# Decoder layer on eight cores: TensorE's order of work within a pair of heads of the cross attention

## The chip, the cores and the metric

The kernel runs on the 8 cores of one Trainium2 chip. Each core computes 4 of the 32 batch elements by itself. The time is the device time in microseconds of the slowest core. Before the change it is 506.9 us, the median of three runs (506.45 to 509.09).

## The reference

One layer of a decoder: a gated linear attention over x, a cross attention of x with a context, and a mixture of experts, each followed by the addition of its input and a layer norm. The change is in the cross attention. Its core, for each element b with 256 rows, 16 heads of 64:

```
k, v = split(context @ w_kv);  q = x @ w_q
dots = einsum('bhid,bhjd->bhij', q, k) * scale
attn = softmax(dots)
out  = einsum('bhij,bhjd->bhid', attn, v)
out  = relu(out @ w_out1) @ w_out2      # then normalised, times gamma
```

What follows it on each row is the routing: logits against 8 experts, softmax, the best two.

## The kernel before, in words

The three parts run one after the other on each core; the first ends at about 124 us of the span, the cross attention fills the time up to about 360, the experts the rest. In the cross attention each of the four elements (n = 0 to 3) goes through `step(n)` (line 1224 for TensorE, 1314 for ScalarE, 1569 for VectorE). Every engine has its own program, a fixed order written out by hand, and the engines are joined by counting semaphores. Nothing is planned at run time: an instruction that waits holds all that stands behind it on its engine.

The heads are worked in 8 pairs (p = 0 to 7), two heads of 64 in the 128 partitions. For a pair:

- `score_pair` (line 1117), TensorE: eight matmuls, the scores of both heads for both halves of the rows, into one of two score buffers (by p % 2). It waits until the exponentials of pair p-2 have been taken.
- `maxima` (1358), VectorE: the row maxima of the pair's scores, made into the bias of the exponential.
- `exponentials` (1298), ScalarE: four activations with the row sums.
- `reciprocals` (1365), VectorE: one over the row sums.
- GpSimd multiplies the exponentials by them (line 1051), four instructions, and signals `normal`.
- `probabilities_transposed` (1137), TensorE: waits for `normal`; eight transposes, as two units `t{p},0` and `t{p},1`. ScalarE copies the first from PSUM (line 1296), VectorE the second (1356).
- `weigh_values` (1149), TensorE: waits for these copies; eight matmuls against the values, unit `o{p}`, copied by ScalarE.

All results of TensorE but the scores are "units", which pass through a ring of four PSUM banks in the order of the list ORDER (built by `start_units` and `end_units`, 877 and 883). The unit k waits until the unit k-4 has been copied out (`bank`, 1073). The list has `t{p},0`, `t{p},1`, a unit of the next element, `o{p-1}`, a routing unit; the scores are not in it.

TensorE's step begins with the values (four units), with the scores of pair 2 between them; those of pairs 0 and 1 were made at the end of the step before. In the loop over pairs, the iteration p transposes pair p, makes the scores of pair p+3 (for p up to 4), works on a unit of the next element (`ahead`: "c", the transposed context, at p = 4; "k0", "k1", "k2", keys, at 5, 6, 7; none in the last element), weighs the values of pair p-1, and takes a unit of the routing of the element before (`routed`: "g" transposed rows at p = 1, "l" logits at 2, "r" ranks at 4; none in element 0).

VectorE's order in its iteration p is:

```
if 0 < p < PAIRS - 3: reciprocals(n, p + 1)
copy_unit(n, f"t{p},0"); copy_unit(n, f"t{p},1")
if p + 3 < PAIRS: maxima(n, p + 3)
if PAIRS - 4 <= p < PAIRS - 2: reciprocals(n, p + 2)
```

and behind that, for n > 0, the routing: `route_logits` (1438) at p = 2, `route_choice` (1449) at 3, `route_blocks` (1467) at 4, `route_slots` (1488) at 5. The reciprocal of pair 2 stands before the copies of p = 1, that of pair 4 before those of p = 3, that of pair 5 before those of p = 4, that of pair 6 behind the maxima of pair 7.

ScalarE's order in its iteration p is: the copy of `t{p},0`, the exponentials of pair p+2, the copy of the next element's unit, the copy of `o{p-1}`, the copy of a routing unit, and at p = 3 the routing's exponential (1308).

After the loop come `weigh_values` of pair 7, keys "k3", the transposed rows "x", the projection of the heads (`project_heads`, 1161), queries, the output projection and the queries and first scores of the next element.

Of the kernel before, what the change touches and what calls it, by code (L numbers as in the profile page):

```python
# [840 lines left out]
def cross_attention_pass(nc, block, sems, shared, weights, router, experts, x, context, gamma, x_out, finish_before, before):  # L841
# [11 lines left out]
    PAIRS = INNER // P  # L853
# [17 lines left out]
    def ahead(n, p):  # L871
        return AHEAD_AT.get(p) if n < B - 1 else None

    def routed(n, p):
        return ROUTED_AT.get(p) if n > 0 else None
# [38 lines left out]
    with ExitStack() as ctx:  # L914
# [153 lines left out]
        def _(pe):  # L1068
# [4 lines left out]
            def bank(n, unit):  # L1073

                if number(n, unit) >= 4:
                    pe.wait_ge(*drained_at(*ORDER[number(n, unit) - 4]))
                return unit_bank(n, unit)

            def drained(n, unit):

                pe.wait_ge(*drained_at(n, unit))

            def transposed(n, unit, src, loaded):

                pe.wait_ge(loaded, (0 if n is None else n + 1) * 16 + 17)
                to = bank(n, unit)
                for kt in range(KT):
                    for tt in range(TT):
                        mm = nc.tensor.transpose(to[:, kt * T + tt * P:kt * T + tt * P + P],  # L1089
                                                 src[:, tt, kt * P:kt * P + P], ident[:])  # L1090
                mm.then_inc(unit_ready, 1)

            def keys_or_queries(n, unit):

                w, src = (wkv, cT) if unit[0] == "k" else (wq, xT)
                if n is None:
                    weights.wait_for(pe, unit[0])
                to = bank(n, unit)
                for m in range(2):
                    p = 2 * int(unit[1]) + m  # L1100
                    for kt in range(KT):
                        mm = multiply(nc, to[:, m * T:m * T + T], w[:, kt, p * P:p * P + P], src[:, kt, :],
                                      kt == 0, kt == KT - 1)
                mm.then_inc(unit_ready, 1)

            def values(n, u):

                if n == 0:
                    weights.wait_for(pe, "v")
                to = bank(n, f"v{u}")  # L1110
                st, half = divmod(u, 2)
                for kt in range(KT):
                    mm = multiply(nc, to[:, :], cT[:, kt, st * P:st * P + P],
                                  wkv[:, kt, INNER + half * 512:INNER + half * 512 + 512], kt == 0, kt == KT - 1)
                mm.then_inc(unit_ready, 1)

            def score_pair(e, p):


                pe.wait_ge(exp_made, e * PAIRS + p + 1)  # L1120
                for tt in range(TT):
                    for j in range(2):
                        rows = slice(DH * j, DH * j + DH)
                        mm = nc.tensor.matmul(score[:, 2 * (p % 2) + j, tt, :], qT[rows, p, tt * P:tt * P + P], kT[rows, p, :],  # L1124
                                              start=True, stop=True, tile_position=(DH * j, 0), skip_group_check=True)
                mm.then_inc(scores, 1)

            def queries(n, e):

                keys_or_queries(n, "q1")  # L1130
                drained(n, "q0")
                score_pair(e, 0)
                keys_or_queries(n, "q2")
                score_pair(e, 1)
                keys_or_queries(n, "q3")

            def probabilities_transposed(n, p):

                pe.wait_ge(normal, n * PAIRS + p + 2)
                for tt in range(TT):  # L1140
                    to = bank(n, f"t{p},{tt}")
                    for j in range(2):
                        for st in range(TT):
                            m = 2 * j + st
                            mm = nc.tensor.transpose(to[:, m * P:m * P + P], E[:, p % 4, j, tt, st * P:st * P + P],  # L1145
                                                     ident[:])
                    mm.then_inc(unit_ready, 1)

            def weigh_values(n, p):

                drained(n, f"t{p},0")
                drained(n, f"t{p},1")
                to = bank(n, f"o{p}")
                for st in range(TT):
                    for j in range(2):
                        heads = slice(DH * j, DH * j + DH)
                        mm = nc.tensor.matmul(to[heads, 0:T], V[:, st, p, j, :], PT[:, p % 2, 2 * j + st, :], start=st == 0,  # L1157
                                              stop=st == TT - 1, tile_position=(0, DH * j), skip_group_check=True)
                mm.then_inc(unit_ready, 1)

            def project_heads(n):
                if n == 0:
                    weights.wait_for(pe, "h")
                    weights.wait_for(pe, "z")
                drained(n, f"o{PAIRS - 1}")
                to = bank(n, "h")
                for m in range(KT):
                    for p in range(PAIRS):
                        mm = multiply(nc, to[:, m * T:m * T + T], w1[:, p, m * P:m * P + P], oT[:, p, :], p == 0, p == PAIRS - 1)
                mm.then_inc(unit_ready, 1)  # L1170

            def project_out(n):
                drained(n, "h")
                to = bank(n, "z")
                for tt in range(TT):
                    for kt in range(KT):
                        mm = multiply(nc, to[:, tt * D:tt * D + D], hT[:, kt, tt * P:tt * P + P], w2[:, kt, :],
                                      kt == 0, kt == KT - 1)
                mm.then_inc(unit_ready, 1)
# [36 lines left out]
            def route(m, unit):  # L1216
                if unit == "g":
                    rows_transposed(m, m - 1)
                elif unit == "l":
                    gate(m)  # L1220
                else:
                    ranks(m, m - 1)

            def step(n):
                last = n == B - 1
                for u in range(4):
                    values(n, u)
                    if u == 1:
                        score_pair(n, 2)
                for p in range(PAIRS):  # L1230
                    probabilities_transposed(n, p)
                    if p + 3 < PAIRS:
                        score_pair(n, p + 3)
                    if ahead(n, p) == "c":
                        transposed(n, "c", c_in, c_loaded)
                    elif ahead(n, p):
                        drained(n, "c")
                        keys_or_queries(n, ahead(n, p))
                    if p >= 1:
                        weigh_values(n, p - 1)  # L1240
                    if routed(n, p):
                        route(n, routed(n, p))
                weigh_values(n, PAIRS - 1)
                if last:
                    project_heads(n)
                    project_out(n)
                    return
                keys_or_queries(n, "k3")
                transposed(n, "x", x_in, x_loaded)
                project_heads(n)  # L1250
                drained(n, "x")
                keys_or_queries(n, "q0")
                project_out(n)
                queries(n, n + 1)
# [9 lines left out]
            for i in range(B - 1):  # L1264
                step(i)
            step(B - 1)
            for unit in ROUTING:
                last_element[f"pe_{unit}"] = lambda unit=unit: route(B, unit)
# [968 lines left out]
```

## Time and profile before

| | |
|---|---|
| median of three runs | 506.9 us |
| lowest, highest | 506.45, 509.09 us |
| the profiled execution | 503.96 us |
| its span, slowest core (core 4) | 502.1 us |
| spans of the eight cores | 495.5 to 502.1 us |
| TensorE busy, core 4 | 437.4 us (87%) |
| VectorE, ScalarE, GpSimd busy | 263.7, 192.0, 160.4 us |

The span goes from the first to the last instruction of a core. Times in rows count from its start. PE is TensorE's matmuls, PEld its weight loads, DVE VectorE, ACT ScalarE, POOL GpSimd; L1145 is line 1145 of the kernel. In the loop over pairs, TensorE's groups are known by their lines: L1145 the transposes of the probabilities, L1124 the scores, L1157 the weighed values, L1187, L1198, L1209 and L1211 the routing, L1089 transposed inputs, L50 all matrix products made by `multiply`. An idle time is the time in which an engine had nothing running before the instruction, with who released it behind the arrow. PEclk is the granted clock of TensorE as a share of full speed.

### The profile page before, as it was taken

The page shows a single profiled execution, that of the slowest core. Times are in us where ns is not written, and L with a number is a line of the kernel's source. Part 1 is how long each engine was busy: PE and PEld are TensorE (multiplying, and loading weights), DVE is VectorE, ACT ScalarE, POOL GpSimd, SP SyncE. Part 2 cuts the span into 40 slices and gives each one's busy share as a digit, 9 for nine tenths or more (in the row PEclk, how much of TensorE's full clock was granted, in tenths as well). Part 3 has the DMA queues.
Part 4 walks back from the last instruction along what each step waited for, and adds up shares of the span by engine and source line. Part 5 has one row for each costly group of instructions (what it writes and reads, how often), then busy time and mean ns, then how long its engine had stood idle before and what let it go on. Part 6 is the DMA issues. An engine that isn't in the chain of part 4 may idle for free.

```text
span 502.1 us, 7203 instructions; the slowest of 8 cores (495.5 to 502.1 us)
## 1 busy us (share of the span) xinstructions
PE 437.4 (87%) x2280; PEld 309.3 (62%) x2280; DVE 263.7 (53%) x730; ACT 192.0 (38%) x530; POOL 160.4 (32%) x276
## 2 busy tenths in 40 slices
PE   4398989888999999999999999997788899999800
PEld 3266767656856787567856678564646577666600
DVE  0968888963137305575166814579357244322334
ACT  5323243323458623774147731684121222221003
POOL 5300202010424401445024631247516455443202
PEclk9789899988999999999999999999979999999955
DMA  6743262524391010001010010292232211211062
GB/s 187 204 117 106 55 186 77 127 73 126 92 284 60 0 49 20 23 22 45 22 42 2 0 44 2 56 265 78 77 105 68 72 46 41 62 54 50 20 167 84
DMA packets 36464, 40.29 MB, mean 80 GB/s; under 512 B 4963, under 2 KB 31844, under 8 KB 36425
## 3 DMA queue, kind: packets, MB, share of 16 engines
q1 hardware_dynamic: 33452, 32.46, 23.8%
q0 software_dynamic: 2976, 7.38, 4.6%
q8 instruction: 20, 0.33, 0.3%
q14 instruction: 16, 0.13, 0.1%
HBM read 25.60 MB, written 11.47 MB: 74 GB/s over the span
## 4 chain that ended last, share of the span: by engine, by line
PE 64%; DVE 8%; issue 3%; ACT 2%; DMA 2%; POOL 1%; another core or an unknown queue 1%; ACTq 0%; SPq 0%; DVEq 0%; POOLq 0%
PE c_ring L50 23%; PE e_hps L50 8%; PE e_yps L50 7%; PE c_score L1124 6%; PE c_ring L1157 5%; PE c_ring L1145 5%; PE g_grp L443 2%; PE e_tps L1962 2%; DVE c_acc L2102 1%; POOL c_E L1051 1%; DMA e_share<-expert_shares 1%; PE e_xps L1933 1%; PE e_hps L1951 1%; PE c_ring L1089 1%
## 5 line engine op out<-in xcount | busy, mean ns | idle before, releaser
L1051 POOL TENSOR_SCALAR c_E<-c_E,c_recip 128x256 f32<-128x256 f32 x128 | 59.0, 480 | 77.8 <-DVE c_recip L1367 77.8
L1303 ACT ACTIVATE c_E<-c_score,c_bias 128x256 f32<-128x256 f32 x128 | 59.0, 482 | 0.3
L1361 DVE TENSOR_REDUCE c_top<-c_score 128x4 f32<-128x1024 f32 x32 | 39.1, 1223 | 19.2 <-PE c_score L1124 19.0
L50 PE MATMUL e_hps<-c_w,e_xbT 128*128 x92 | 45.0, 613 | 0.0
L50 PE MATMUL e_yps<-e_w,e_hT 128*128 x184 | 43.5, 379 | 0.0
L1891 POOL DMA_INDIRECT expert_shares<-e_y_sb,e_xb x23 | 24.6, 1068 | 44.3 <-DVE e_y_sb L2073 40.6
L1145 PE MATMUL c_ring<-s_ident,c_E 128*128 128x128 f32 x256 | 34.7, 278 | 4.5 <-POOL c_E L1051 4.5
L1145 PEld LDWEIGHTS c_ring<-s_ident,c_E 128*128 128x128 f32 x256 | 28.0, 142 | 14.6 <-POOL c_E L1051 7.7
L1124 PE MATMUL c_score<-c_kT,c_qT 64*128 64x256 f32 x256 | 36.3, 402 | 0.5 <-ACT c_E L1303 0.5
L50 PEld LDWEIGHTS e_yps<-e_w,e_hT 128*128 128x128 f32 x184 | 33.2, 190 | 3.9
L2066 DVE COPY e_hT<-e_tps 128x512 f32<-128x512 f32 x23 | 15.9, 691 | 36.6 <-PE e_tps L1962 34.4
L1157 PE MATMUL c_ring<-c_PT,c_V 128*64 128x256 f32 x256 | 33.8, 390 | 0.7 <-DVE c_PT L1356 0.7
L443 PE MATMUL g_grp<-g_level_x,g_level_k 128*128 128x256 f32 x128 | 31.3, 397 | 2.8 <-issue 2.8
L443 PEld LDWEIGHTS g_grp<-g_level_x,g_level_k 128*128 128x128 f32 x128 | 25.3, 199 | 9.5 <-issue 5.9
L50 PE MATMUL c_ring<-c_xT,c_wq 128*128 128x256 f32 x128 | 30.9, 386 | 0.0
L1372 DVE BATCH_NORM_STATS2 c_stats<-c_ring 128x6 f32<-128x256 f32 x8 | 3.1, 423 | 53.0 <-PE c_ring L50 53.0
L50 PE MATMUL c_ring<-c_cT,c_wkv 128*128 128x256 f32 x128 | 30.2, 383 | 0.0
L2028 ACT ACTIVATE e_h_f<-e_hps 128x512 f32<-128x512 f32 x23 | 13.7, 597 | 41.4 <-PE e_hps L50 41.4
L1356 DVE COPY c_PT<-c_ring 128x512 f32<-128x512 f32 x32 | 21.8, 683 | 14.1 <-PE c_ring L1145 13.6
L50 PE MATMUL c_ring<-c_wkv,c_cT 128*128 128x512 f32 x64 | 29.2, 599 | 0.0
L1124 PEld LDWEIGHTS c_score<-c_kT,c_qT 64*128 64x128 f32 x256 | 22.0, 186 | 11.2 <-issue 7.6
L50 PE MATMUL c_ring<-c_oT,c_w 128*128 128x256 f32 x128 | 28.4, 380 | 0.5 <-ACT c_oT L1296 0.5
(228 smaller groups left out, 777.7 us busy)
## 6 DMA issues: line engine op xcount, KB each, us to landing
c_w<-in_L_ffn_w_dram SPq DMA_DIRECT2D x8, 512.0 KB, 11.4
e_w<-in_L_ffn_w_dram SPq DMA_DIRECT2D x8, 512.0 KB, 10.6
dispatched_rows<-s_unfilled SPq DMA_DIRECT2D x1, 3036.0 KB, 16.5
c_wkv<-in_L_xattn_w_kv_dram SPq DMA_DIRECT2D x4, 512.0 KB, 7.1
e_share<-expert_shares SPq DMA_DIRECT2D x8, 256.0 KB, 6.2
g_level_x<-g_level_q SPq DMA_DIRECT2D x16, 96.0 KB, 2.3
g_x_in<-in_x_dram SPq DMA_DIRECT2D x4, 256.0 KB, 9.0
g_base_x<-g_base_f SPq DMA_DIRECT2D x16, 64.0 KB, 2.0
```

Source lines behind the costliest of these rows:

```text
L50: return nc.tensor.matmul(out, w, m, start=first, stop=last, skip_group_check=True)
L443: mm = nc.tensor.matmul(to[:, 256 * m:256 * m + 256], level_k[:, lev, c * T + b * P:c * T + b * P + P], level_x[:, lev, c, :, b * 64:b * 6 ...
L1051: ins = nc.gpsimd.tensor_scalar(e, e, recip[:, p % 4, j, tt:tt + 1], 1.0, ALU.mult, ALU.mult)
L1124: mm = nc.tensor.matmul(score[:, 2 * (p % 2) + j, tt, :], qT[rows, p, tt * P:tt * P + P], kT[rows, p, :], start=True, stop=True, tile_posi ...
L1145: mm = nc.tensor.transpose(to[:, m * P:m * P + P], E[:, p % 4, j, tt, st * P:st * P + P], ident[:])
L1157: mm = nc.tensor.matmul(to[heads, 0:T], V[:, st, p, j, :], PT[:, p % 2, 2 * j + st, :], start=st == 0, stop=st == TT - 1, tile_position=(0 ...
L1303: ins = nc.scalar.activation(E[:, p % 4, j, tt, :], score[:, 2 * (p % 2) + j, tt, :], ACT.Exp, bias=bias[:, p % 4, j, tt:tt + 1], scale=SCALE,
L1356: dve.tensor_copy(to, view(unit_bank(n, unit))).then_inc(dve_read, 1)
L1361: dve.tensor_reduce(top[:, p % 4], score[:, 2 * (p % 2):2 * (p % 2) + 2], AX.X, ALU.max).then_inc(top_made, 1)
L1891: nc.gpsimd.indirect_dma_start(shares, bass.IndirectOffsetOnAxis(xb[:, b % XB, D:D + 1].bitcast(I32), 0), y_sb[:, b % YB, :], None, bounds ...
L2028: nc.scalar.activation(h_f[:, b % 2], hps[:, b % 2], ACT.Relu).then_inc(h_made, 1)
L2066: dve.tensor_copy(flat(hT[:, b % 2]), tps[:, b % 2]).then_inc(hT_made, 1)
```

## The change

In TensorE's loop over the pairs, the scores of pair p+3 are issued behind the unit of the next element and the weighed values of pair p-1, no longer between the transposes of pair p and these. The order of the ring's units is the same, and the other engines' programs are the same.

```diff
@@ -1229,8 +1229,6 @@
                         score_pair(n, 2)
                 for p in range(PAIRS):
                     probabilities_transposed(n, p)
-                    if p + 3 < PAIRS:
-                        score_pair(n, p + 3)
                     if ahead(n, p) == "c":
                         transposed(n, "c", c_in, c_loaded)
                     elif ahead(n, p):
@@ -1238,6 +1236,8 @@
                         keys_or_queries(n, ahead(n, p))
                     if p >= 1:
                         weigh_values(n, p - 1)
+                    if p + 3 < PAIRS:
+                        score_pair(n, p + 3)
                     if routed(n, p):
                         route(n, routed(n, p))
                 weigh_values(n, PAIRS - 1)
```

## Rows read from the trace of the kernel before

**Rows 1.** The page, chain that ended last: shares of the span by engine.

```profile
PE 64%; DVE 8%; issue 3%; ACT 2%; DMA 2%; POOL 1%; another core or an unknown queue 1%; ACTq 0%; SPq 0%; DVEq 0%; POOLq 0%
```

**Rows 2.** Waits, 150.69 to 350.44 us: us in total, times, longest.

```profile
PE c_ring L1145 <- POOL c_E L1051: 4.5, 5, 1.4
```

**Rows 3.** Timeline, TensorE, element 0: start, duration (us), group [idle before].

```profile
152.72 1.09 PE L1145 MATMUL c_ring<-s_ident,c_E 128*128 128x128 f32 x8
...
156.44 1.09 PE L1145 MATMUL c_ring<-s_ident,c_E 128*128 128x128 f32 x8 [0.49 <-POOL c_E L1051]
157.46 1.13 PE L1124 MATMUL c_score<-c_kT,c_qT 64*128 64x256 f32 x8
158.52 1.08 PE L1157 MATMUL c_ring<-c_PT,c_V 128*64 128x256 f32 x8
159.54 1.09 PE L1145 MATMUL c_ring<-s_ident,c_E 128*128 128x128 f32 x8
...
162.64 1.09 PE L1145 MATMUL c_ring<-s_ident,c_E 128*128 128x128 f32 x8
...
166.33 1.09 PE L1145 MATMUL c_ring<-s_ident,c_E 128*128 128x128 f32 x8
...
170.09 1.09 PE L1145 MATMUL c_ring<-s_ident,c_E 128*128 128x128 f32 x8
```

**Rows 4.** Timeline, VectorE, element 0, pairs 5 (maxima) and 4 (reciprocal).

```profile
158.64 1.23 DVE L1361 TENSOR_REDUCE c_top<-c_score 128x4 f32<-128x1024 f32 x1 [0.38 <-PE c_score L1124]
...
159.98 0.17 DVE L1367 RECIPROCAL c_recip<-c_total 128x4 f32<-128x4 f32 x1
```

**Rows 5.** Timeline, TensorE, element 2.

```profile
270.91 1.09 PE L1145 MATMUL c_ring<-s_ident,c_E 128*128 128x128 f32 x8
...
274.93 1.07 PE L1145 MATMUL c_ring<-s_ident,c_E 128*128 128x128 f32 x8
...
278.00 1.09 PE L1145 MATMUL c_ring<-s_ident,c_E 128*128 128x128 f32 x8
...
282.74 1.09 PE L1145 MATMUL c_ring<-s_ident,c_E 128*128 128x128 f32 x8 [0.81 <-POOL c_E L1051]
```

**Rows 6.** Timeline, VectorE, element 2.

```profile
275.11 0.17 DVE L1444 TENSOR_TENSOR r_logit<-c_ring,r_gate_b 128x16 f32<-128x16 f32 x1 [0.56 <-PE c_ring L1198]
...
275.72 0.17 DVE L1367 RECIPROCAL c_recip<-c_total 128x4 f32<-128x4 f32 x1
...
277.11 1.22 DVE L1361 TENSOR_REDUCE c_top<-c_score 128x4 f32<-128x1024 f32 x1 [0.38 <-PE c_score L1124]
...
278.64 0.17 DVE L1452 TENSOR_REDUCE r_total<-r_exps 128x2 f32<-128x16 f32 x1
...
280.47 0.17 DVE L1367 RECIPROCAL c_recip<-c_total 128x4 f32<-128x4 f32 x1
```

**Rows 7.** Timeline, GpSimd, element 2: the normalisation of pair 5.

```profile
280.84 1.84 POOL L1051 TENSOR_SCALAR c_E<-c_E,c_recip 128x256 f32<-128x256 f32 x4 [2.91 <-DVE c_recip L1367]
```

**Rows 8.** Timeline, TensorE, element 3: T(6).

```profile
343.07 1.09 PE L1145 MATMUL c_ring<-s_ident,c_E 128*128 128x128 f32 x8
```

**Rows 9.** Timeline, VectorE, element 3: maxima of pair 7, reciprocal of 6.

```profile
339.34 1.22 DVE L1361 TENSOR_REDUCE c_top<-c_score 128x4 f32<-128x1024 f32 x1
...
340.81 0.17 DVE L1367 RECIPROCAL c_recip<-c_total 128x4 f32<-128x4 f32 x1
```

**Rows 10.** Windows, core 4: stretch, length, busy time by engine, PEclk, DMA share, GB/s.

```profile
336.21:350.40 14.19, 10.66 (x85) 7.05 (x83) 12.86 (x52) 8.24 (x28) 8.18 (x16) 1.00 0.38 120
350.00:400.00 50.00, 41.84 (x174) 28.76 (x175) 23.20 (x96) 8.82 (x19) 22.91 (x25) 0.93 0.27 85
368.00:370.00 2.00, 2.00 (x11) 1.94 (x12) 0.52 (x2) 0.00 (x0) 0.00 (x0) 0.50 0.08 28
```

**Rows 11.** Windows, core 7, the same columns.

```profile
350.00:400.00 50.00, 40.22 (x180) 27.15 (x179) 23.48 (x100) 8.83 (x19) 22.49 (x25) 1.00 0.27 82
```

**Rows 12.** Spans and granted clocks of the cores.

```profile
core 0: 501.1 us, clock 0.950
```

## The prediction

> **What bounds the kernel now.** I read the page first: TensorE carries 64% of the chain that ended last, no other engine over 8% [rows 1]. So a delay on TensorE inside the cross attention is a delay of the end, unless it falls where TensorE waited anyway. The list of waits, cut to the eight-pair loops of the four elements, then says how much it waits there: 4.5 us in five waits, all of them transposes waiting for GpSimd's normalised probabilities [rows 2]. The timeline of TensorE shows the loop of element 0 [rows 3]: a group of transposes T takes 1.02 us, scores S 1.06, weighed values W 1.02, together the 3.10 us from T(3) to T(4). (T(p), S(p), W(p) are the groups of pair p; a time after "at" is a start.)
>
> What decides is how soon S(p+3) feeds VectorE. VectorE's program has the maxima of pair p+3 *ahead of* the reciprocal of pair p+2, which releases GpSimd's normalisation and then T(p+2). Four lags of that chain, each read where nothing else was in the way: scores' start to the maxima 1.18 us (157.46 to 158.64), maxima to the reciprocal behind them 1.34 (158.64 to 159.98) [rows 3, 4], reciprocal to T 2.27 (280.47 to 282.74), of which the last 1.90 is from GpSimd's start at 280.84 [rows 5 to 7]. So where VectorE is waiting for the scores, T(p+2) can't start sooner than **4.79 us** after S(p+3). Before the change S(p+3) starts 1.02 after T(p), and an undisturbed T(p+2) 6.20 after it: 5.18 us are there for 4.79, a slack of 0.39.
>
> **The change, part by part.** Nothing is added or taken away: the same matmuls, semaphore waits and DMAs. At p = 0 there is neither a unit of the next element nor a W, so nothing moves. At p = 1, 2, 3, S goes behind W(p-1), 1.02 us later; at p = 4 behind W(3) and, except in the last element, the four transposes of the context, 0.59 us more (T(4) to T(5) takes 3.69, 162.64 to 166.33 [rows 3], for 3.10 elsewhere). From p = 5 there are no scores. The rows kept in order behind S (the routing groups) stay behind it. No queue of SyncE or GpSimd is passed; the context's reload is only needed an element later.
>
> W and the context's transposes go earlier by 1.06. What they need is there: the probabilities of p-1 were copied an iteration before, and the ring's banks are free by then. I cost that at nothing; ScalarE's copy of W's result stands behind the exponentials and does not get to it sooner by more than some tenths. Scores also wait for the exponentials of p+1 (their two buffers); later they wait less, a gain of 0.06 at most in T(1), where the waiting is already hidden.
>
> *Element 0* (no routing). T(1) at 152.72, so S(4) at 152.72 + 2.04 = 154.76 and T(3) from 159.55 on: as before (159.54). S(5) = T(2) + 2.04 = 158.48; + 4.79 = 163.27 for T(4), before at 162.64 [rows 3]: **+0.63**. S(6) = 159.54 + 2.04 = 161.58, so T(5) from 166.37 on; TensorE itself gets there later, at 163.27 + 3.69 = 166.96. S(7) ends then, so it starts at 165.90 and allows T(6) from 170.69, while TensorE gets there at 166.96 + 3.76 (before: 166.33 to 170.09) = 170.72. So +0.63 stays.
>
> *Elements 1 and 2* (alike but for a shift; the rows are element 2's [rows 5, 6]). T(2) at 270.91 hangs on the maxima of pair 3, not moved. S(5) at 270.91 + 2.04 = 272.95, maxima at 274.13, over 1.34 later at 275.47, 0.36 after the routing's first step had started (275.11). From there to the reciprocal of pair 4 it is 0.61 (275.11 to 275.72), and 2.28 to T(4): 278.37 for 278.00, +0.37. The larger one is next. S(6) at 274.93 + 2.04 = 276.97 where it was 275.93 (277.11 less 1.18); maxima at 278.15 for 277.11; the routing's choice begins behind them, 1.34 after, at 279.49, where it was 278.64 (there it had waited a little for ScalarE); it and the reciprocal of pair 5 stand in one queue, 1.83 us apart (278.64 to 280.47), so the reciprocal is at 281.32 and T(5) at 283.59 for 282.74: **+0.85**, in which the 0.37 is contained, since TensorE comes to T(5) early and waits (0.81 us before, 1.4 after). Then S(7): T(4) at 278.37 + 1.02 + 0.59 + 1.02 = 281.00, so T(6) is possible from 285.8 on (4.79 later), and TensorE wants it at 283.59 + 3.76 = 287.35. No more is added; VectorE's longer routing steps run some 0.9 later, and T(5) and all that needs their copies as well.
>
> *Element 3* has no next element's units to hide anything: after T(5), TensorE has 2.04 us per pair. T(5) comes 0.85 late by the same sums. The maxima of pair 7 followed a copy, not the scores (339.34), and do so again, 0.85 later; the reciprocal of pair 6 (340.81) and T(6) (343.07) are bound by them [rows 8, 9], so they shift by 0.85 as well, not by 0.85 more. Everything behind hangs on VectorE's chain or on TensorE: +0.85.
>
> **Sum:** 0.63 + 3 × 0.85 = **3.18 us**. The order W before S occurs nowhere in the trace. I took the 1.02 us of W before T (158.52 to 159.54); the loop's other borders take 1.02 (T before S) and 1.06 (S before W) [rows 3]. An error of 0.06 either way at three such places an element gives -0.7 to +0.7 us; I take 0, since the nearest row is W's own. The sum stands against the profiled execution: 503.96 (span 502.1) + 3.18 = 507.1. That execution was 2.9 below the median of the runs shown, 506.9; a shift adds to either, so I forecast **510.1 us**.
>
> What makes this a loss is that VectorE never takes a ready reciprocal ahead of a waiting maxima step: before the change the reciprocal of pair 5 was at 280.47, behind 3.36 us of maxima and routing [rows 6]. The Trainium skill, page "TensorE: Matmul & The Clock Gate", section "Architectural detail: the array is 16× 32×32, not 1× 128×128", says that VectorE's queue is strictly first in, first out, while TensorE can at least pull weight loads forward; by that rule, with which the trace agrees, the sum is 3.18, and with a VectorE that let reciprocals pass it would be about 0.
>
> **The rivals.**
>
> *A clock that falls (slower still).* TensorE's granted clock is 1.00 (2.4 GHz) through the last element's end, although it is idle 3.5 of 14.2 us there [rows 10]. But at 368 to 370, behind a sparser stretch, it is 0.50 (1.2 GHz). The change makes the loop of element 3 sparser by about 0.9 us. Were a half-clock stretch to follow, it would cost what the one of core 4 costs: the mean of 0.93 over 50 us [rows 10] is 7 us at half speed, 3.5 us lost. Time: 510.1 + 3.5 = 513.6. Against it: by my sums no wait in the loops grows past 2 us, and they held 1.00 with a quarter of the time idle. The same page of the Trainium skill, section "A second HAM failure mode: psum-queue depth-cycling", tells of a kernel whose short idle stretches between groups made the clock oscillate; no row of these loops shows that. Chance 0.1.
>
> *A clock stretch avoided (part of the loss given back).* Core 7 has 1.00 over 350 to 400, where core 4, the slowest, has 0.93 [rows 10, 11]. Where the half-clock stretches fall may change once the expert stage starts 3 us later. If the slowest core lost its 3.5 us, the time would be set by the next core, 501.1 against 502.1 [rows 12]: a gain of 1.0, time 509.1, and if the others gained too, down to 507. Chance 0.22.
>
> *Not slower: the delay is absorbed and W pays.* In elements 1 to 3 the chain to T(5) went through ScalarE, which copies W(2)'s result before the routing's exponential; W(2) now comes 1.06 sooner, and the choice on VectorE could begin up to 0.15 us sooner (278.49 for 278.64). This decides if the maxima of pair 6 end before 278.5, which needs S(6) at or before 275.97. Then 3 × 0.15 = 0.45 us are gained: 506.4. S(6) will start at about 276.97 by every duration in the rows, a full 1.0 too late; only lags much shorter than read would save it. Chance 0.05.
>
> **How the numbers follow.** The forecast's own case has 0.63: 510.1, with 508.8 to 511.3 for the unknown border and the runs' scatter. The range reaches into both clock cases: 507.5 to 513.0. A measurement of this kernel tells about 0.5% (2.5 us) from no change, so 3.18 is just above it: of the main case about 0.56 lies over the bound and 0.07 under; the falling clock gives slower 0.1; the avoided stretch is mostly within, with 0.01 slower and 0.02 faster; the absorbed case within 0.04, faster 0.01. Slower 0.67, same 0.30, faster 0.03.
>
> **What the changed profile would show.** TensorE's idle time before the transposes, 4.5 us, grows to about 8: a new wait of some 0.6 before T(4) in element 0, 0.35 in the others, and about 1.4 before T(5) in elements 1 and 2, 1.9 in element 3. From T(2) to T(5) it is 12.68 us in element 2 for 11.83; T(2) itself doesn't move. The reciprocals of pairs 4 and 5 start 0.4 and 0.85 later against T(2). From the start of element 0's loop to the end of element 3's, the distance is 3.2 us longer, on every core alike. Wrong would be: T(5) unmoved, a border W to S far from 1.02, a granted clock under 1.00 in the loops, or a second delay behind T(6).

## The result, and the profile after

The changed kernel took 507.53 us (median of 22 runs), the kernel before 504.55 us (22 runs, the three of the start among them). The ratio is 1.0048, with a 95% interval of 1.0031 to 1.0066: slower by 2.4 us, in an interval of 1.6 to 3.3. Executions in which one half of the chip ran disturbed, its cores longer than the others at a lower clock, are left out of all ratios, and in a profile the cores of such a half are left out of all distances. The changed kernel has 19 executions without such a half; their median is 507.25 us.

The profiled execution's cores (span and mean granted clock; [rows 12] is the same view of before):

```profile
core 0: 504.5 us, clock 0.942
core 1: 504.5 us, clock 0.944
...
core 4: 500.5 us, clock 0.954
```

Cores 0 and 1 are the slowest, 504.5 us; it was core 4 with 502.1. What follows is of core 1 unless said otherwise. The list of waits, from T(0) of element 0 to the head projection of element 3 (us in total, times, longest), answers to [rows 2]:

```profile
DVE c_top L1361 <- PE c_score L1124: 19.1, 20, 1.8
...
PE c_ring L1145 <- POOL c_E L1051: 6.6, 8, 1.9
```

and of before, core 4, for the first of them:

```profile
DVE c_top L1361 <- PE c_score L1124: 6.1, 16, 0.4
```

TensorE's wait for normalised probabilities rose from 4.5 us in five pieces to 6.6 in eight, and 7.6 on core 4, which has the ninth (the wait before T(7), 0.98, is hidden on core 1 by something told below). The first row grew most: VectorE waits 20 times, 19.1 us, for scores at its maxima, where it had waited 16 times, 6.1 us. That time is not lost in itself; what counts is what stands behind the maxima.

TensorE's timeline in element 2, from T(2) to T(5) (L1145 transposes, L1157 weighed values, L1124 scores); compare [rows 5]:

```profile
272.11 1.09 PE L1145 MATMUL c_ring<-s_ident,c_E 128*128 128x128 f32 x8
...
274.14 1.13 PE L1124 MATMUL c_score<-c_kT,c_qT 64*128 64x256 f32 x8
...
276.12 1.07 PE L1145 MATMUL c_ring<-s_ident,c_E 128*128 128x128 f32 x8
277.12 1.08 PE L1157 MATMUL c_ring<-c_PT,c_V 128*64 128x256 f32 x8
278.14 1.13 PE L1124 MATMUL c_score<-c_kT,c_qT 64*128 64x256 f32 x8
279.54 1.09 PE L1145 MATMUL c_ring<-s_ident,c_E 128*128 128x128 f32 x8 [0.27 <-POOL c_E L1051]
...
284.74 1.09 PE L1145 MATMUL c_ring<-s_ident,c_E 128*128 128x128 f32 x8 [1.44 <-POOL c_E L1051]
```

T(2) to T(3) is 4.01 us (before: 4.02), then T(4) waits 0.27 and T(5) waits 1.44, where only T(5) had waited, 0.81. T(2) to T(5) is 12.63 us for 11.83. VectorE in the same stretch; compare [rows 6]:

```profile
275.32 1.23 DVE L1361 TENSOR_REDUCE c_top<-c_score 128x4 f32<-128x1024 f32 x1 [1.40 <-PE c_score L1124]
...
276.66 0.17 DVE L1444 TENSOR_TENSOR r_logit<-c_ring,r_gate_b 128x16 f32<-128x16 f32 x1
...
277.27 0.17 DVE L1367 RECIPROCAL c_recip<-c_total 128x4 f32<-128x4 f32 x1
...
279.32 1.22 DVE L1361 TENSOR_REDUCE c_top<-c_score 128x4 f32<-128x1024 f32 x1 [1.30 <-PE c_score L1124]
...
280.66 0.16 DVE L1452 TENSOR_REDUCE r_total<-r_exps 128x2 f32<-128x16 f32 x1
...
282.48 0.17 DVE L1367 RECIPROCAL c_recip<-c_total 128x4 f32<-128x4 f32 x1
```

Each step can be read off: the scores of pair 6 start at 278.14, their maxima 1.18 later at 279.32, the routing's choice 1.34 later (280.66), the reciprocal of pair 5 1.82 after that (282.48) and T(5) 2.26 after the reciprocal (284.74). In element 0, T(4) is the one that waits; compare [rows 3]:

```profile
156.00 1.09 PE L1145 MATMUL c_ring<-s_ident,c_E 128*128 128x128 f32 x8 [0.55 <-POOL c_E L1051]
...
158.04 1.14 PE L1124 MATMUL c_score<-c_kT,c_qT 64*128 64x256 f32 x8
159.11 1.09 PE L1145 MATMUL c_ring<-s_ident,c_E 128*128 128x128 f32 x8
...
162.82 1.09 PE L1145 MATMUL c_ring<-s_ident,c_E 128*128 128x128 f32 x8 [0.55 <-POOL c_E L1051]
...
166.36 1.09 PE L1145 MATMUL c_ring<-s_ident,c_E 128*128 128x128 f32 x8
```

T(2) to T(4) is 6.82 us for 6.20, T(2) to T(5) 10.36 for 9.89.

Because these distances repeat to some hundredths on most cores in every profile, I used one of them as the measure of the experiments: **D**, from the start of T(0) in element 0 to the start of element 3's head projection. It is 199.7 us before (all eight cores within 199.72 to 199.81) and 202.63 after (seven of eight cores within 202.63 to 202.75; core 1 has 203.49, as it was 0.4 and 0.5 us longer behind T(7) in elements 1 and 2; in element 2, 0.20 of that is a wait for a copy by ScalarE, and what makes the rest is not known).

| us | before | after | difference | forecast |
|---|---|---|---|---|
| element 0, T(0) to the next T(0) | 56.26 | 56.73 | +0.47 | +0.63 |
| element 1 | 58.20 | 59.01 | +0.81 | +0.85 |
| element 2 | 58.20 | 59.01 | +0.81 | +0.85 |
| element 3, T(0) to the projection | 27.07 | 27.88 | +0.81 | +0.85 |
| D | 199.73 | 202.63 | +2.90 | +3.18 |

The remainder, from the projection to the end of a core's span, was 149.9 us in the mean of the eight cores both before and after (single cores 147.3 to 152.4). The profiles show no part of the change outside D.

### The profile page after: what moved, and what is told of

The parts are those of the page before. It is cut to its first block, busy times and chain, and to the rows that moved or that the text cites. A ratio compares the mean times of both kernels' runs of the same rounds, so it can differ in the third digit from the quotient of the medians.

```text
span 504.5 us, 7203 instructions; the slowest of 8 cores (500.5 to 504.5 us)
## 1 busy us (share of the span) xinstructions
PE 441.6 (88%) x2280; PEld 311.9 (62%) x2280; DVE 261.1 (52%) x730; ACT 191.0 (38%) x530; POOL 160.0 (32%) x276
## 4 chain that ended last, share of the span: by engine, by line
PE 60%; DVE 9%; issue 4%; POOL 3%; DMA 3%; ACT 1%; another core or an unknown queue 1%; SPq 0%; POOLq 0%; ACTq 0%; DVEq 0%
PE c_ring L50 22%; PE e_yps L50 7%; PE e_hps L50 7%; PE c_score L1124 6%; PE c_ring L1145 5%; PE c_ring L1157 4%; PE e_tps L1962 2%; PE g_grp L443 2%; POOL c_E L1051 1%; DVE c_top L1361 1%; DMA e_share<-expert_shares 1%; PE e_xps L1933 1%; POOL dispatched_rows L1039 1%; PE e_hps L1951 1%; DVE c_acc L2102 1%
## 5 line engine op out<-in xcount | busy, mean ns | idle before, releaser
L1145 PE MATMUL c_ring<-s_ident,c_E 128*128 128x128 f32 x256 | 35.4, 282 | 6.6 <-POOL c_E L1051 6.6
L1145 PEld LDWEIGHTS c_ring<-s_ident,c_E 128*128 128x128 f32 x256 | 28.5, 144 | 17.1 <-POOL c_E L1051 10.6
L1124 PE MATMUL c_score<-c_kT,c_qT 64*128 64x256 f32 x256 | 36.9, 407 | 0.0
L1157 PE MATMUL c_ring<-c_PT,c_V 128*64 128x256 f32 x256 | 34.7, 398 | 0.4 <-DVE c_PT L1356 0.4
L1124 PEld LDWEIGHTS c_score<-c_kT,c_qT 64*128 64x128 f32 x256 | 22.3, 188 | 14.2 <-issue 11.8
L50 PE MATMUL c_ring<-c_wkv,c_cT 128*128 128x512 f32 x64 | 30.5, 621 | 0.0
L50 PE MATMUL c_ring<-c_oT,c_w 128*128 128x256 f32 x128 | 28.6, 381 | 0.8 <-ACT c_oT L1296 0.7
L50 PEld LDWEIGHTS c_ring<-c_xT,c_wq 128*128 128x128 f32 x128 | 24.1, 194 | 5.9 <-ACT c_qT L1296 2.0
```

The lines of the kernel that those rows point to most:

```text
L50: return nc.tensor.matmul(out, w, m, start=first, stop=last, skip_group_check=True)
```

## The experiments

Theory: VectorE takes its instructions in their order, so maxima that come later hold the reciprocals and the routing behind them, and through them T. Rivals: the loss lies in TensorE's own borders between groups, or in its clock.

| run | D, us | ratio to before, 95% interval |
|---|---|---|
| before | 199.73 | 1 |
| the change | 202.63 | 1.0048 (1.0031 to 1.0066) |
| the change, again | 202.63 | 1.0095 (1.0063 to 1.0128), five executions |
| only pair 6 late | 202.2 | 1.0050 (1.0028 to 1.0072) |
| all late but pair 6 | 200.49 | 1.0019 (0.9997 to 1.0041) |
| change, reciprocal 5 ahead of choice | 201.45 | 1.0047 (1.0024 to 1.0070) |
| change, reciprocals ahead of maxima | 199.75 | no ratio |
| pair 6 half as late | 201.0 | profile only |
| before, reciprocal 5 ahead of choice | 197.95 | 0.9949 (0.9933 to 0.9966); again: 1.0000 (0.9974 to 1.0026) |
| the same, context before scores | 197.80 | 0.9974 (0.9951 to 0.9997) |
| the same, pair 7 late | 198.82 | profile only |

**One group of scores alone.** The edit, in the kernel before:

```diff
-                    if p + 3 < PAIRS:
+                    if p + 3 < PAIRS and not (p == 3):
                         score_pair(n, p + 3)
...
                         weigh_values(n, p - 1)
+                    if p + 3 < PAIRS and (p == 3):
+                        score_pair(n, p + 3)
```

> Only the scores of pair 6 (the iteration p = 3) go behind the weighed values; those of pairs 4, 5 and 7 are where they were before. The distance D from the first transposes of element 0 to the projection of the heads in element 3 is 199.75 us before and about 202.7 with the whole change. Theory (VectorE's queue: the routing's choice and the reciprocal of pair 5 stand behind the maxima of pair 6): this one move carries nearly all of elements 1 to 3. From T(2) to T(5) element 2 takes about 12.6 us (11.83 before), element 0 keeps its 9.9, D is 202.1 to 202.3, and the time rises by 0.4 to 0.5%. Rival (the loss comes from TensorE's own borders or is spread over all four moved groups): a quarter of the loss, D about 200.5, the time up by 0.1 to 0.2%.

D was 202.19 to 202.49 on six cores and the ratio 1.0050; cores 3 and 6 had 203.86, for a reason told in the next section. Element 0 kept its T(2) to T(5) (9.93 for 9.89), elements 1 and 2 lost 0.81 each, as with the whole change, and element 3 lost 0.81 to 1.11. Core 4's TensorE in element 2, T(2) to T(5):

```profile
270.08 1.09 PE L1145 MATMUL c_ring<-s_ident,c_E 128*128 128x128 f32 x8
...
274.10 1.07 PE L1145 MATMUL c_ring<-s_ident,c_E 128*128 128x128 f32 x8
...
276.11 1.13 PE L1124 MATMUL c_score<-c_kT,c_qT 64*128 64x256 f32 x8
277.18 1.09 PE L1145 MATMUL c_ring<-s_ident,c_E 128*128 128x128 f32 x8
...
282.71 1.09 PE L1145 MATMUL c_ring<-s_ident,c_E 128*128 128x128 f32 x8 [1.61 <-POOL c_E L1051]
```

T(3) to T(4) is 3.08 us, without a wait; T(5) comes 6.60 us after the scores of pair 6, which is 1.18 + 1.34 + 1.82 + 2.26 again. The theory holds for this group, and the rival of an even spread falls.

**Its complement**, the same edit with `p != 3` for `p == 3`:

> The complement: the scores of pairs 4, 5 and 7 go behind the weighed values, those of pair 6 stay. Theory: element 0 loses its 0.5 us (T(4) waits for the maxima of pair 5), elements 1 and 2 have T(4) some 0.35 later but T(5) where it was (T(2) to T(5) 11.83 us as before), and element 3 loses about 0.4, as the maxima of pair 7 now wait for the scores instead of the copy. D is about 200.6, +0.9, the time within 0.3% of before. The two halves need not add up to the whole. Rival (spread over all moves): D about 202, three quarters of the loss, +0.4%.

D was 200.49, +0.76: element 0 +0.47, elements 1 and 2 +0.00, element 3 +0.29 (27.36), where 0.4 was expected. Element 2, T(2), T(4), T(5) of core 4:

```profile
268.53 1.09 PE L1145 MATMUL c_ring<-s_ident,c_E 128*128 128x128 f32 x8
...
275.96 1.09 PE L1145 MATMUL c_ring<-s_ident,c_E 128*128 128x128 f32 x8 [0.26 <-POOL c_E L1051]
...
280.35 1.09 PE L1145 MATMUL c_ring<-s_ident,c_E 128*128 128x128 f32 x8 [0.63 <-POOL c_E L1051]
```

T(4) waits 0.26 for normalised probabilities as with the whole change, but T(5) waits 0.63 and stands 11.82 us behind T(2), as before: TensorE only comes 0.18 us later to a wait that was there anyway. So three of the four moved groups cost next to nothing in elements 1 and 2. The two halves add up to 3.2, the whole is 2.9: in element 3 the smaller delay is covered by the larger.

**Half a dose.** The weighed values of pair 2 are split, four matmuls ahead of the scores and four behind (`weigh_values` is told which half to do; that part of the edit is not shown):

```diff
+                    if p == 3:
+                        weigh_values(n, p - 1, [0])
                     if p + 3 < PAIRS:
                         score_pair(n, p + 3)
...
-                        weigh_values(n, p - 1)
+                        weigh_values(n, p - 1, [1] if p == 3 else range(TT))
```

> A half dose. In the kernel before, only at p = 3, the first four of the eight matmuls of the weighed values of pair 2 go ahead of the scores of pair 6, the other four stay behind them. The scores are 0.51 us late instead of 1.02. Theory (everything behind the maxima of pair 6 in VectorE's queue moves with them, less the little time by which the choice had waited for ScalarE): the full dose gave 0.81 for 1.04, so a slack of 0.23; the half dose gives 0.51 - 0.23 = 0.28 in each of elements 1 to 3: T(2) to T(5) 12.1 us in element 2, D 200.6. Rival (a cost per changed border of TensorE, not a delay that is passed on): 0.81 again or more, D over 202; or nothing below a threshold, D 199.7.

Measured were 12.20 us from T(2) to T(5) in elements 1 to 3, +0.38, and a D of 201.0. I had overlooked what the split costs: the halves take 0.58 and 0.59 us, not 0.51. Core 7, T(3), half, scores, half, T(5):

```profile
273.29 1.07 PE L1145 MATMUL c_ring<-s_ident,c_E 128*128 128x128 f32 x8
274.29 0.65 PE L1159 MATMUL c_ring<-c_PT,c_V 128*64 128x256 f32 x4
274.87 1.13 PE L1124 MATMUL c_score<-c_kT,c_qT 64*128 64x256 f32 x8
275.93 0.65 PE L1159 MATMUL c_ring<-c_PT,c_V 128*64 128x256 f32 x4
...
281.47 1.09 PE L1145 MATMUL c_ring<-s_ident,c_E 128*128 128x128 f32 x8 [1.03 <-POOL c_E L1051]
```

The scores start 1.58 us behind T(3), 0.58 later than before (1.00); with the full dose they start 2.01 behind it. So 0.58 of delay cost 0.38 and 1.01 cost 0.81: between the two doses the loss grows by as much as the delay, 0.43 us, and 0.20 us of slack come first. A cost per border, the rival, would have given 0.81 or more.

**The reciprocal ahead of the routing's choice**, in the changed kernel. VectorE only:

```diff
-                    if 0 < p < PAIRS - 3:
+                    if 0 < p < PAIRS - 4:
                         reciprocals(n, p + 1)
...
-                    if PAIRS - 4 <= p < PAIRS - 2:
+                    if PAIRS - 5 <= p < PAIRS - 2:
                         reciprocals(n, p + 2)
```

> The changed kernel, with VectorE's reciprocal of pair 5 moved ahead of the routing's choice (directly behind the maxima of pair 6); no work is taken away. Theory: the wait before T(5), 1.4 us in elements 1 and 2 and 1.9 in element 3, goes. T(2) to T(5) falls in element 2 from 12.64 to about 11.3. But VectorE's load is the next bound: its routing steps behind the maxima of pair 7 end at the same time as with the change, so the copy of the second transposes of pair 5 is late and T(6)'s second half waits some 0.5 us for its bank; element 3 keeps its 0.8. D about 201.2, +0.3% against before. Rival (T(5) is held by something else, by the clock or by ScalarE's exponentials): the wait before T(5) stays over 1 us and D at 202.7.

D was 201.45, T(2) to T(5) in element 2 11.52 and T(5) to T(7) 8.00 for 7.53. Core 4, T(5) and the two halves of T(6):

```profile
284.95 1.06 PE L1145 MATMUL c_ring<-s_ident,c_E 128*128 128x128 f32 x8 [0.32 <-DVE c_PT L1356]
...
288.69 0.66 PE L1145 MATMUL c_ring<-s_ident,c_E 128*128 128x128 f32 x4
289.62 0.66 PE L1145 MATMUL c_ring<-s_ident,c_E 128*128 128x128 f32 x4 [0.28 <-DVE c_PT L1356]
```

and VectorE there (reciprocal of pair 5, copies of pairs 4 and 5):

```profile
281.98 0.17 DVE L1367 RECIPROCAL c_recip<-c_total 128x4 f32<-128x4 f32 x1
...
284.12 0.68 DVE L1356 COPY c_PT<-c_ring 128x512 f32<-128x512 f32 x1
...
288.88 0.69 DVE L1356 COPY c_PT<-c_ring 128x512 f32<-128x512 f32 x1
```

T(5) no longer waits for GpSimd, so it was the reciprocal's place in the queue that had held it. What is late next is a bank: T(5) waits 0.32 for the copy of pair 4 (284.12), the second half of T(6) 0.28 for that of pair 5 (288.88). Of the 1.1 us gained at T(5) in elements 1 and 2, 0.64 stay at the element's end; element 3 is 0.1 us longer than with the change (27.99 for 27.88).

**All reciprocals ahead of the maxima**, in the changed kernel:

```diff
-                    if 0 < p < PAIRS - 3:
+                    if p == 1:
                         reciprocals(n, p + 1)
...
+                    if 0 < p < PAIRS - 2:
+                        reciprocals(n, p + 2)
                     if p + 3 < PAIRS:
                         maxima(n, p + 3)
-                    if PAIRS - 4 <= p < PAIRS - 2:
-                        reciprocals(n, p + 2)
```

> The changed kernel, with VectorE's reciprocals of pairs 3 to 6 each ahead of the maxima of the pair that follows them in its queue. Theory: no transposes wait behind maxima any more. Element 0: T(4) does not wait, T(2) to T(5) 9.75 us (10.36 with the change). Elements 1 and 2: T(2) to T(5) about 11.2, but the second half of T(6) waits for its bank behind the routing's blocks, so that T(5) to T(7) is about 8.2 and the element has the length of before. Element 3: +0.75, since the copy of pair 5 and the reciprocal of pair 7 stand behind the later maxima of pair 7 and the blocks. D about 200.2, between before (199.73) and the change (202.63). Rival (the change costs something beside the hold in VectorE's queue): D stays above 201.

D was 199.75 on cores 2 and 4, for before's 199.73. T(4) stands 6.20 us behind T(2) in element 0 and 7.09 in the others, exactly as before the change: T(4) and T(5) no longer wait behind later maxima. That the change costs nothing without the hold is not shown by this, since VectorE's order is another one as well and the kernel before was not run with it; the next experiment bears on that. Element 0 had its 9.75 us but lost 0.30 from T(5) to T(7), which I had not expected. Elements 1 and 2 divided otherwise than I wrote (11.48 and 7.58, for 11.2 and 8.2) with a length 0.3 us under before's. Element 3 was 27.53, +0.46. Five cores had a D of 200.7 to 201.0, all of the excess in element 3, where the granted clock fell to 0.50 on just these five. On core 0, T(7) took 1.97 us instead of 1.09:

```profile
343.61 1.97 PE L1145 MATMUL c_ring<-s_ident,c_E 128*128 128x128 f32 x8 [0.99 <-POOL c_E L1051]
```

with these windows around it:

```profile
342.00:345.00 3.00, 2.01 (x13) 1.56 (x10) 2.72 (x10) 0.62 (x2) 2.24 (x6) 0.76 0.00 0
345.00:348.00 3.00, 3.00 (x19) 1.59 (x17) 2.28 (x11) 0.74 (x2) 2.18 (x3) 0.67 0.12 45
```

Core 6 was 0.27 us quicker in elements 1 and 2 than all others; why stays open. There is no ratio for this version.

**The same move in the kernel before.** VectorE's order is changed as two experiments up (the reciprocal of pair 5 ahead of the choice), with the scores where they were:

> The kernel before (scores directly behind the transposes) with the reciprocal of pair 5 ahead of the routing's choice. Theory: T(5) waits for nothing in elements 1 and 2, 0.8 us less each; what follows it finds its banks free, so the gain stays. Element 3 gains nothing at its end, because T(6) there hangs on the maxima of pair 7, which do not move. D is about 198.1, 1.6 us less than 199.75, the time 0.3% lower than before. Rival (VectorE's load sets the end of the loop in every element): T(5) earlier, T(6) not, D within 0.3 of 199.75.

D was 197.95, 1.78 less, and the ratio 0.9949. VectorE now has the reciprocal of pair 5 ahead of the choice (core 4, element 2):

```profile
275.13 0.17 DVE L1367 RECIPROCAL c_recip<-c_total 128x4 f32<-128x4 f32 x1
275.33 0.17 DVE L1452 TENSOR_REDUCE r_total<-r_exps 128x2 f32<-128x16 f32 x1
```

and T(5) stands 10.87 us behind T(2) for 11.83, without a wait:

```profile
267.60 1.09 PE L1145 MATMUL c_ring<-s_ident,c_E 128*128 128x128 f32 x8
...
278.47 1.07 PE L1145 MATMUL c_ring<-s_ident,c_E 128*128 128x128 f32 x8
```

Set beside the late version with the same order on VectorE (the reciprocal ahead of the choice), this prices the move of the scores once more: 201.45 less 197.95 is 3.50 us, more than the change's 2.90 (0.46 in element 0, 1.01 in each of elements 1 and 2, 1.02 in element 3). So late scores cost no less when the reciprocal of pair 5 is ahead of the choice. In elements 1 and 2, T(2) to T(5) is 11.52 for 10.87 and T(5) to T(7) 8.00 for 7.64; the waits in them are the ones for VectorE's copies shown above, and T(4) is 0.34 later.

It ran once more on another chip:

> The reciprocal of pair 5 ahead of the choice in the kernel before, once more: D 197.95, time 0.35 to 0.5% lower than before, no core with a half-clock stretch in the loops of elements 1 and 2, whose waits are gone.

D was 197.93 to 198.05 again, but the ratio 1.0000 (0.9974 to 1.0026). The loops' gain is certain; for the whole kernel the two runs say 0.5% and nothing, their intervals do not meet, and why is open.

**The borders of TensorE.** In that kernel, the context's transposes first at p = 4 (transposes of the probabilities, of the context, scores, weighed values):

```diff
+                    if ahead(n, p) == "c":
+                        transposed(n, "c", c_in, c_loaded)
                     if p + 3 < PAIRS:
                         score_pair(n, p + 3)
-                    if ahead(n, p) == "c":
-                        transposed(n, "c", c_in, c_loaded)
-                    elif ahead(n, p):
+                    if ahead(n, p) and ahead(n, p) != "c":
```

> The faster kernel (scores early, reciprocal of pair 5 ahead of the choice), with only the context's transposes at p = 4 put ahead of the scores of pair 7. Tests the price of borders on TensorE. Theory: transposes behind transposes save 0.14 to 0.16 us, seen in element 0 as T(2) to T(5) 9.75 for 9.89; in elements 1 and 2 T(5) comes 0.14 sooner but T(5) to T(7) grows by as much, since VectorE's blocks set it. D 197.8. Rival (the 0.16 seen with the change came from another place): 9.89 stays.

D was 197.80, T(2) to T(5) in element 0 9.75 for 9.89, and in elements 1 and 2 the 0.15 us gained at T(5) were lost again before T(7): all as expected. With rounds:

> The version with the shortest distance so far, timed: scores early, the reciprocal of pair 5 ahead of the routing's choice, the context's transposes at p = 4 ahead of the scores of pair 7. D is 197.80 us, 1.93 less than before. Theory: the whole 1.9 us reach the end, 0.4% less time, like the version without the last step (0.5% less, D 197.95). Rival (what the loop gives back is lost again in the experts' part, for instance to a lower clock): no change.

D was the same, 197.8 on five cores; on the three others it was up to 198.22, all of the excess in element 3, where the clock fell behind a wait of 1.5 us before T(6). There is no ratio for it. The repetition, together with the change and the version above on one chip:

> The same with the context's transposes first at p = 4: D 197.80, time 0.4 to 0.5% lower than before; not to be told from the version without that step (0.15 us, 0.03%).

gave 0.9974 (0.9951 to 0.9997), the fastest of the three there by its median, 502.4 us for 503.06 before.

**Pair 7 alone late**, at p = 4 behind the context's transposes and the weighed values:

```diff
-                    if p + 3 < PAIRS:
+                    if p < 4:
                         score_pair(n, p + 3)
...
                         weigh_values(n, p - 1)
+                    if p == 4:
+                        score_pair(n, p + 3)
```

> The faster kernel, with the scores of pair 7 alone behind the context's transposes and the weighed values, as the change has them. Theory: element 0 gains 0.15 at the border; in elements 1 and 2 the maxima of pair 7 are 0.5 us later, and with them the routing's blocks and the copy that T(6)'s second half needs: T(5) to T(7) 8.1 to 8.2 for 7.64, +0.4 each; element 3 +0.3. D 198.9 for 197.95. Rival (TensorE alone sets elements 1 and 2): D 197.5, all three gain the 0.15.

D was 198.8 to 198.9 on four cores and 199.17 on cores 4 and 6, whose clock fell in element 3; elements 1 and 2 lost 0.48 each (57.84 for 57.36). Core 4, T(5) and the halves of T(6):

```profile
282.39 1.07 PE L1145 MATMUL c_ring<-s_ident,c_E 128*128 128x128 f32 x8
...
286.14 0.66 PE L1145 MATMUL c_ring<-s_ident,c_E 128*128 128x128 f32 x4
287.33 0.66 PE L1145 MATMUL c_ring<-s_ident,c_E 128*128 128x128 f32 x4 [0.54 <-DVE c_PT L1358]
```

T(5) does not wait, but the second half of T(6) waits 0.54 for VectorE's copy. With the hold of pair 5 gone, the copy that stands behind the maxima of pair 7 in VectorE's queue decides. Element 3 lost 0.05, not 0.3.

**The clock.**

> The changed kernel once more, beside the two faster versions on one chip. Theory: +0.5 to +0.6% against before, D 202.6 on cores without a half-clock stretch. Open is how often a core shows granted clock 0.50 in the loops: on four cores of eight in element 3 so far, where it cost nothing, none in elements 0 to 2, and on two cores in element 2 with only pair 6 late, where it cost 1.7 us. If that is chance, some core here shows such a stretch in element 1 or 2.

D was 202.62 to 202.65 on four cores; no core had a half-clock stretch in elements 0 to 2, four had 28.2 to 28.6 us in element 3 for 27.88, three of them with such a stretch. The ratio, 1.0095, rests on five executions and is above what D can give (2.9 of 503 us are 1.0058). The same holds for the version with reciprocal 5 moved, on the same chip (1.0000, where D alone would give 0.9965). Between these two the times do follow D: their ratios are 0.95% apart, their D 4.68 us or 0.93%. So it is the distance of both to the kernel before that does not fit, and that stays unexplained.

## Why the prediction was right or wrong

**The base was wrong.** The step that failed is the sentence "a shift adds to either, so I forecast 510.1": of two bases 2.9 us apart I took the median of three runs, 506.9, and let the profiled execution's 503.96 go. Over 22 runs the kernel before has 504.55: this term of the sum was 2.35 us too high. With that base the forecast shift of 3.18 gives 507.7 and the measured one of 2.90 in the loops 507.45; measured were 507.53. The range was put on the same base: its low end, 507.5, lies between the median of all runs, 507.53, and that of the 19 named above, 507.25, when it should have lain 2 to 3 us lower. So the forecast came out too high although its mechanism held. The chance of 0.67 for "slower" went by a bound of 0.5%: 1.0048 lies just under it, on the side of "same" (0.30), though its interval leaves out 1.

**The shift** was 10% too large: 3.18 forecast, 2.90 in the loops. The largest oversized term, 0.16 of the 0.28, is the border at p = 4. I let 0.59 us stand for the context's transposes and 1.02 for those of the probabilities ahead of them; side by side the two take 0.93 and 0.54, 0.15 less together in each of three elements. In element 0 that comes off the sum, 0.47 for 0.63. In the others the delay is passed on through VectorE, and they came out 0.04 under by hundredths in each lag (T(3) to the scores 2.02 for 2.04, the choice 1.82 for 1.83, the reciprocal to T(5) 2.26 for 2.27). The border W to S, the only one without a row, had its 1.02 to a hundredth (277.12 to 278.14).

**The chain** held where it can be read: T(4) of element 0 +0.62 for 0.63, T(4) of element 2 +0.34 for 0.37, T(5) +0.81 for 0.85, T(6) and T(7) no further delay (T(5) to T(7) 7.53 both times), element 3 shifted once and not twice, T(2) unmoved, the wait before transposes 7.6 us on core 4 for "about 8". The experiments show its cause: in elements 1 to 3 one moved group of four carries the loss, two doses of delay cost what they exceed 0.20 us of slack by, and with the reciprocals ahead of the maxima T(4) stands where it stood before and T(5) no longer waits. The Trainium skill's rule on VectorE's strict order (page "TensorE: Matmul & The Clock Gate", section "Architectural detail: the array is 16× 32×32, not 1× 128×128"), by which I had set the sum, is what the trace shows here.

**The absorbed case** did not occur; T(5) moved by its full delay. As the forecast said, the maxima of pair 6 start a whole microsecond too late for it.

**The falling clock** I had thought unlikely, 0.1, because the loops had held 1.00. It happened, in part, and a clock under 1.00 in the loops was one of my own signs of being wrong. Windows of core 1 in element 3 (length, busy times, PEclk third from the end); compare [rows 10]:

```profile
340.00:345.00 5.00, 3.13 (x25) 2.10 (x25) 4.32 (x21) 2.47 (x10) 2.38 (x6) 0.96 0.55 186
345.00:348.00 3.00, 3.00 (x15) 1.54 (x14) 2.76 (x10) 2.57 (x10) 1.37 (x4) 0.50 0.00 0
348.00:352.00 4.00, 3.65 (x31) 2.62 (x32) 3.76 (x13) 1.82 (x4) 3.03 (x7) 1.00 0.00 0
```

After the wait of 1.87 us before T(5), TensorE ran at 0.50 (1.2 GHz) for 3 us; the clock fell in this way on four cores of this execution, and on all eight in element 3 with only pair 6 late, behind 1.9 us. There it cost nothing on the way to the projection: T(5) to the projection is 9.5 us on core 0 with such a stretch (344.11 to 353.60) and on core 4 without (341.64 to 351.14), since TensorE would have waited 0.32 and 0.98 us anyway. That is also why core 1 lacks the wait before T(7). Where nothing waits, it costs: with only pair 6 late, core 3 in element 2 shows

```profile
281.62 1.88 PE L1145 MATMUL c_ring<-s_ident,c_E 128*128 128x128 f32 x8 [1.62 <-POOL c_E L1051]
```

and the windows around it

```profile
270.00:280.90 10.90, 10.00 (x80) 6.68 (x79) 7.62 (x24) 8.58 (x32) 4.09 (x10) 1.00 0.01 2
...
282.50:284.00 1.50, 1.50 (x7) 1.41 (x6) 1.40 (x4) 1.31 (x5) 1.20 (x3) 0.50 0.00 0
```

and needed 9.21 us from T(5) to T(7) for 7.53. Cores 3 and 6 of that execution lost 1.68 us this way. The Trainium skill, page "TensorE: Matmul & The Clock Gate", tells in the section "A second HAM failure mode: psum-queue depth-cycling" of short idle stretches that make the clock oscillate. The traces agree in so far as the clock fell on some cores behind single waits of 1.5 to 1.9 us, and on five cores behind three shorter ones in a row (0.45, 1.22 and 0.99 us, all reciprocals ahead of the maxima). The price in my sum, 3.5 us, was too high: it was 1.7 in element 2, and at most 1.2 in element 3. In the two profiled executions of the change it cost nothing in elements 0 to 2, and 0.3 to 0.7 us in element 3 on three cores of the second.

**The avoided stretch** can't be told apart: the part behind the projection is 149.9 us in the mean before and after.

## What to carry to other kernels

Moving a producer later is free only up to the slack of everything that stands behind its consumer in that consumer's queue. Sum the lags from start to start along that queue and compare them with the distance on the engine that moves; here 4.8 and 6.6 us of lags told the delays of T(4) and T(5) to 0.05 us. Where a short, urgent instruction (a reciprocal of 0.17 us) stands behind long work that is not urgent (the choice, 1.8 us), put it in front: that paid 0.8 us in each of elements 1 and 2, and 0.1 in element 3. And add a forecast shift to the best founded base, with the spread of the bases in the range.

## What the runs showed of the hardware

The loops are far more exact than the kernel's time. In one kernel, distances of 200 us agreed within 0.12 us between all sixteen cores of two executions on two chips (reciprocal 5 ahead of the choice), and within 0.1 us on most cores of the others, while the median of the whole kernel's ratio moved from 0.9949 to 1.0000 for one version with the same D. Below one per cent, a distance in the trace tells two orders of work apart, the time of the kernel hardly.

TensorE's granted clock went to 0.50 for about 3 us behind a single wait of 1.6 us, on two cores of eight (only pair 6 late, element 2), in a stretch in which it had been busy for 10.0 of 10.9 us before. Behind 1.9 us it did so on all eight cores of that execution and on four of eight of the change's; behind 1.5 us before T(6) of element 3 (scores early, reciprocal 5 ahead of the choice, with and without the context's transposes first) on 7 of 40 cores in five profiles; before the change, with no wait above 1.4 us in the loops, on none of eight.
